# A routed block in which the next batch's token selection is done during the current batch

**Profiler page.** How to read it: one execution, slowest core, us unless ns; L and a number is a source line. 1 busy time by engine, 2 the same in 40 slices (tenths; PEclk the granted TensorE clock), 3 DMA queues, 4 the chain that set the end, 5 groups by cost and what they waited for, 6 DMA issues and landing times. The chain is left out here.

```text
span 9884.8 us, 111035 instructions
## 1 busy us (share of the span) xinstructions
PE 7301.2 (74%) x31008; PEld 4187.3 (42%) x31008; DVE 6513.3 (66%) x20184; ACT 2558.3 (26%) x3956; POOL 435.3 (4%) x321
## 2 busy tenths in 40 slices
PE   6999999978988999445606656656665579798596
PEld 1333333237954666333303333333333345565464
DVE  6777777731033666555499999999999558644201
ACT  3555555531011333111101111111111123222121
POOL 0000000000000000000000000000000034200202
PEclk8999999987565999667655665655565789998698
DMA  2222222211300000000000000000000000001123
GB/s 58 27 27 27 27 29 28 30 38 51 128 0 27 0 0 0 14 0 0 6 0 1 2 2 0 2 2 0 2 2 0 21 29 29 9 0 46 56 82 94
DMA packets 154035, 221.07 MB, mean 22 GB/s; under 512 B 41653, under 2 KB 108268, under 8 KB 151542
## 3 DMA queue, kind: packets, MB, share of 16 engines
q1 hardware_dynamic: 147574, 200.16, 8.7%
q0 software_dynamic: 6144, 16.79, 0.6%
HBM read 131.27 MB, written 34.47 MB: 17 GB/s over the span
## 5 line engine op out<-in xcount | busy, mean ns | idle before, releaser
L365 DVE TENSOR_REDUCE la_mx_half<-la_pM 128x1 f32<-128x512 f32 x2048 | 1329.2, 687 | 350.4 <-PE la_pM L568 345.8
L461 ACT ACTIVATE la_pt<-la_pS 128x1024 f32<-128x1024 f32 x1024 | 1024.2, 1025 | 799.4 <-PE la_pS L602 799.1
L568 PE MATMUL la_pM<-la_kS,la_qS 96*128 96x512 bf16 x2048 | 718.8, 390 | 39.8 <-DVE la_mx_half L365 19.9
L602 PE MATMUL la_pS<-la_qS,la_kS 99*128 99x512 bf16 x2048 | 612.0, 380 | 0.7
L616 PE MATMUL la_pO<-la_pt,la_v 128*17 128x512 f32 x4096 | 538.9, 598 | 0.0
L2141 PE MATMUL ds_ps<-ds_qm,ds_past 128*128 128x128 f32 x448 | 129.6, 441 | 520.8 <-issue 505.7
L1844 DVE SCALAR_TENSOR_TENSOR ds_states<-ds_states,ds_shrink,ds_update 128x256 f32<-128x256 f32 x1024 | 490.0, 478 | 0.0
L568 PEld LDWEIGHTS la_pM<-la_kS,la_qS 96*128 96x128 bf16 x2048 | 162.1, 97 | 750.2 <-DVE la_mx_half L365 672.5
L1838 DVE SCALAR_TENSOR_TENSOR ds_update<-ds_ks,ds_vs 128x256 f32 (+1 forms) x1024 | 426.5, 417 | 0.0
L1850 DVE TENSOR_REDUCE ds_peak<-ds_states 128x1 f32<-128x256 f32 x1024 | 421.9, 412 | 4.2 <-issue 4.1
L2058 PE MATMUL ds_ps<-ds_wqkv,ds_xnT 128*128 128x512 f32 (+1 forms) x512 | 323.8, 775 | 30.3 <-ACT ds_xnT L1930 30.3
(11 more groups left out here) (527 smaller groups left out, 14613.9 us busy)
## 6 DMA issues: line engine op xcount, KB each, us to landing
se_eW<-in_eW SPq DMA_DIRECT2D x32, 1024.0 KB, 6.7
se_eWg<-in_eWg SPq DMA_DIRECT2D x16, 1024.0 KB, 9.1
re_w<-in_re_w SPq DMA_DIRECT2D x16, 1024.0 KB, 9.5
la_qS<-la_qp SPq DMA_DIRECT2D x128, 96.0 KB, 2.7
la_kS<-la_kp SPq DMA_DIRECT2D x128, 96.0 KB, 3.1
mw_w<-in_mw_w SPq DMA_DIRECT2D x4, 2304.0 KB, 13.5
x_sb<-in_x SPq DMA_DIRECT2D x8, 1024.0 KB, 12.0
la_qS<-la_qp SPq DMA_DIRECT2D x128, 64.0 KB, 3.1
```

The source lines that it names most:

```text
L365: dve.tensor_reduce(mx_half[:, w // NPART, w % NPART // 8, w % 8 // 2, w % 2:w % 2 + 1], pM[:, bank, :], AX.X, ALU.max).then_inc(turn_take ...
L461: act.activation(pt[:, u % 4, :, :], pS[:, 2 * pr:2 * pr + 2, :], ACT.Exp).then_inc(p_ready, 1)
L568: pe.matmul(pM[:, bank, :], qS[0:QK_ROWS, place, t * P:(t + 1) * P], kS[0:QK_ROWS, place, half * HALF:(half + 1) * HALF], start=True, stop ...
L602: ins = pe.matmul(pS[:, 2 * pr + jj, :], kS[0:QK_ROWS + 3, place, kt * P:(kt + 1) * P], qS[0:QK_ROWS + 3, place, half * HALF:(half + 1) * ...
```

**Timings so far.**

| quantity | value |
|---|---|
| time, median of 3 runs (lowest to highest) | 9869.9 us (9866.57 to 9889.0) |
| the profiled execution: time, span | 9886.59 us, 9884.8 us |
| one batch of the stage, from its first row product (4110.47) to the next batch's (4199.15) | 88.68 us |
| in 4110.5 to 4199.1: TensorE busy, VectorE busy, ScalarE busy | 45.93, 48.52, 12.39 us |
| granted TensorE clock in that stretch | 0.71 |
| comparisons of one batch on VectorE, from the clearing of the counts to the ranks | 4114.15 to 4128.36 |

**Task.**

```python
def _L1_ffn_ref(x, w_router, W_qkv, W_out, g1, g2, W1, W2, W3):
    ...
    scores = x @ w_router
    _, idx = jax.lax.top_k(scores, CAP)              # CAP = 128 of 1024 tokens
    x_sel = jnp.take_along_axis(x, idx[:, :, None], axis=1)
    h = rmsnorm(x_sel, g1)
    qkv = (h @ W_qkv.T).reshape(Bq, CAP, 3, H, HD)
    q, k, v = jnp.moveaxis(qkv, 2, 0)
    att = jnp.einsum('bqhd,bkhd->bhqk', q, k) / math.sqrt(HD)
    ...                                              # causal mask, softmax
    o = jnp.einsum('bhqk,bkhd->bqhd', att, v).reshape(Bq, CAP, Dq)
    x_attn = o @ W_out.T
    h2 = rmsnorm(x_sel + x_attn, g2)
    x_ff = jax.nn.silu(h2 @ W1.T) * (h2 @ W2.T) @ W3.T
    x_proc = x_sel + x_attn + x_ff
    return x.at[jnp.arange(Bq)[:, None], idx].set(x_proc)
```

**Patch.**

`scored` is split into `normalise` and `scores`, the ranking into `compare` (a few tiles at a time) and `select`. The selection of batch 0 and the scores of batch 1 are worked out ahead of the loop. In batch `b` VectorE then does the comparisons of batch `b + 1` in four pieces and its selection, and the normalising and scores of batch `b + 2`. The row, the gathered tokens and the transposed `sel` share the eighth PSUM bank in turn; the gather of batch `b + 1` stands on TensorE between the first two feed-forward products and the transposes of `ff`. The buffer `next_score` and the copy from it are gone.

```diff
 # VectorE, in batch(b, ahead)
-                    link(dve.tensor_copy(score[:, :], next_score[:, :]))
-                    dve.wait_ge(s["row_ready"], (b + 1) * NHALF)
-                    link(dve.memset(count[:, :, :], 0.0))
-                    for t in range(TB):
...
                     dve.wait_ge(s["xs_psum"], b + 1)
-                    link(dve.tensor_copy(xs[:, :], ps[:, 2, 0:D]))
+                    dve.tensor_copy(xs[:, :], ps[:, 7, 0:D]).then_inc(s["xs_taken"], 1)
+                    dve.wait_ge(s["xs_taken"], b + 1)
                     mean_square(xs[:, :], 0)
                     dve.wait_ge(s["rs_ready"], b * 2 + 1)
                     dve.tensor_scalar(h[:, :], xs[:, :], rs[:, 0:1], None, ALU.mult).then_inc(s["h_ready"], 1)
-                    if not last:
-                        scored(b + 1, link)
+                    if ahead > 0:
+                        compare(b + 1, range(0, 3), link)
                     dve.wait_ge(s["qkv_psum"], b + 1)
...
                     dve.tensor_copy(v[:, :], ps[:, 6, 0:D]).then_inc(s["kv_ready"], 1)
+                    if ahead > 0:
+                        compare(b + 1, range(3, 6), link)
...
                     dve.tensor_tensor(a[:, :, :], a[:, :, :], top[:, :].unsqueeze(2).to_broadcast([CAP, NH, CAP]), ALU.subtract).then_inc(s["a_ready"], 1)
+                    if ahead > 0:
+                        compare(b + 1, range(6, 7), link)
                     dve.wait_ge(s["e_ready"], b + 1)
                     link(dve.tensor_reduce(total[:, :], a[:, :, :], AX.X, ALU.add))
                     link(dve.reciprocal(total[:, :], total[:, :]))
+                    if ahead > 0:
+                        compare(b + 1, range(7, 8), link)
                     dve.wait_ge(s["o_psum"], b + 1)
...
+                    if ahead > 0:
+                        select(b + 1, link)
                     dve.wait_ge(s["attn_psum"], b + 1)
...
                         dve.tensor_tensor(ff[:, f:f + w], gate[:, f:f + w], ps[:, 2 + n, 0:w], ALU.mult).then_inc(s["ff_ready"], 1)
+                    if ahead > 1:
+                        normalise(b + 2, link)
                     dve.wait_ge(s["down_psum"], b + 1)
                     dve.tensor_tensor(delta[:, :], delta[:, :], ps[:, 6, 0:D], ALU.add).then_inc(s["delta_ready"], 1)
+                    if ahead > 1:
+                        scores(b + 2, link)
...
 # VectorE, ahead of and around the loop
-                scored(0, link)
-                with hinted(dve, 0, B - 1) as b:
-                    batch(b)
-                batch(B - 1, last=True)
+                for b in range(2):
+                    normalise(b, link)
+                    scores(b, link)
+                    if b == 0:
+                        compare(0, range(TB), link)
+                        select(0, link)
+                with hinted(dve, 0, B - 2) as b:
+                    batch(b, 2)
+                batch(B - 2, 1)
+                batch(B - 1, 0)
 # ScalarE: the row copies of batch b + 1 first, the copies of selT after gained(0)
-                        act.activation(row[:, half * HALF:(half + 1) * HALF], ps[:, half, :], ACT.Copy).then_inc(s["row_ready"], 1)
+                        act.activation(row[:, half * HALF:(half + 1) * HALF], ps[:, 7, :], ACT.Copy).then_inc(s["row_ready"], 1)
...
+                def batch(b, ahead):
+                    if ahead:
+                        rows(b + 1)
...
 # TensorE
+                def rows(b, first=False):
                     for half in range(NHALF):
                         pe.wait_ge(s["spread_ready"], b * TB + (half + 1) * 4)
-                        pe.matmul(ps[:, half, :], ones[:, :], spread[:, 4 * half:4 * half + 4, :].rearrange("p t q -> p (t q)"),
+                        if half:
+                            pe.wait_ge(s["row_ready"], b * NHALF + 1)
+                        elif not first:
+                            pe.wait_ge(s["xs_taken"], b)
+                        pe.matmul(ps[:, 7, :], ones[:, :], spread[:, 4 * half:4 * half + 4, :].rearrange("p t q -> p (t q)"),
                                   start=True, stop=True).then_inc(s["row_psum"], 1)
+
+                def gather(b):
                     for t in range(TB):
                         pe.wait_ge(s["sel_ready"], b * TB + t + 1)
-                        ins = pe.matmul(ps[:, 2, 0:D], sel[:, t, :], xn[:, t, :], start=(t == 0), stop=(t == TB - 1))
+                        ins = pe.matmul(ps[:, 7, 0:D], sel[:, t, :], xn[:, t, :], start=(t == 0), stop=(t == TB - 1))
                     ins.then_inc(s["xs_psum"], 1)
...
+                def batch(b, ahead):
+                    if ahead:
+                        rows(b + 1)
...
+                    pe.wait_ge(s["x_done"], b * TB)
                     turn_h(0)
...
                     ins.then_inc(s["qkv_psum"], 1)
+                    for n in range(2):
+                        if n:
+                            pe.wait_ge(s["selT_ready"], b * 2 + 1)
+                        elif ahead:
+                            pe.wait_ge(s["row_ready"], (b + 2) * NHALF)
+                        else:
+                            pe.wait_ge(s["xs_taken"], b + 1)
+                        for t in range(4 * n, 4 * n + 4):
+                            ins = pe.transpose(ps[:, 7, (t % 4) * P:(t % 4 + 1) * P], sel[:, t, :], k.ident[:, :])
+                        ins.then_inc(s["selT_psum"], 1)
...
                     ins.then_inc(s["up_psum"], 1)
+                    pe.wait_ge(s["selT_ready"], (b + 1) * 2)
+                    if ahead:
+                        gather(b + 1)
                     pe.wait_ge(s["ff_ready"], (b + 1) * 2)
```

More of the change, by code:

```diff
@@ L1442, in routed_block @@
         minus_half, keep, offset = sb("minus_half", [P, 1]), sb("keep", [P, NT]), sb("offset", [P, NT])
-        xn, prod, score, next_score, spread = sb("xn", [P, TB, D]), sb("prod", [P, TB, D]), sb("score", [P, TB]), sb("next_score", [P, TB]), sb("spread", [P, TB, P])
+        xn, prod, score, spread = sb("xn", [P, TB, D]), sb("prod", [P, TB, D]), sb("score", [P, TB]), sb("spread", [P, TB, P])
         row, hits, ties, count, rank = sb("row", [P, T]), sb("hits", [P, T]), sb("ties", [P, P]), sb("count", [P, 3, TB]), sb("rank", [P, TB])
@@ L1452, in routed_block @@
         ps = mem.enter_context(nc.psum_tensor("rb_ps", [P, 8, HALF], F32))
-        names = ("weights_in", "spread_ready", "row_psum", "row_ready", "sel_ready", "xs_psum", "selT_psum", "selT_ready", "ms_ready", "rs_ready",
+        names = ("weights_in", "spread_ready", "row_psum", "row_ready", "sel_ready", "xs_psum", "xs_taken", "selT_psum", "selT_ready", "ms_ready", "rs_ready",
                  "h_ready", "hT_psum", "hT_ready", "qkv_psum", "q_ready", "kv_ready", "s_psum", "a_ready", "e_ready", "aT_psum", "aT_ready", "o_psum",
@@ L1479, in _, with normalise @@
                 dve.wait_ge(s["weights_in"], 16 * len(loads))
-                def scored(b, link):
+                def normalise(b, link):
                     dve.wait_ge(s["xs_psum"], b)
@@ L1486, in scored, with scores, compare, select @@
                     link(dve.tensor_tensor(prod[:, :, :], xn[:, :, :], router[:, :].unsqueeze(1).to_broadcast([P, TB, D]), ALU.mult))
-                    link(dve.tensor_reduce(next_score[:, :], prod[:, :, :], AX.X, ALU.add))
+                def scores(b, link):
+                    link(dve.tensor_reduce(score[:, :], prod[:, :, :], AX.X, ALU.add))
+                    dve.wait_ge(s["row_psum"], b * NHALF)
                     for t in range(TB):
-                        dve.tensor_scalar(spread[:, t, :], k.ident[:, :], next_score[:, t:t + 1], None, ALU.mult).then_inc(s["spread_ready"], 1)
-                def batch(b, last=False):
+                        dve.tensor_scalar(spread[:, t, :], k.ident[:, :], score[:, t:t + 1], None, ALU.mult).then_inc(s["spread_ready"], 1)
+                def compare(b, tiles, link):
+                    if 0 in tiles:
+                        dve.wait_ge(s["row_ready"], (b + 1) * NHALF)
+                        link(dve.memset(count[:, :, :], 0.0))
+                    for t in tiles:
+                        mine, own = score[:, t:t + 1], slice(t * P, (t + 1) * P)
+                        if t > 0:
+                            link(dve.tensor_scalar(hits[:, 0:t * P], row[:, 0:t * P], mine, None, ALU.is_ge, ALU.add, accum_out=count[:, 0, t:t + 1]), wait=False)
+                        link(dve.tensor_scalar(hits[:, t * P:T], row[:, t * P:T], mine, None, ALU.is_gt, ALU.add, accum_out=count[:, 1, t:t + 1]), wait=False)
+                        link(dve.scalar_tensor_tensor(ties[:, :], row[:, own], mine, before[:, :], ALU.is_equal, ALU.mult, accum_out=count[:, 2, t:t + 1]))
+                def select(b, link):
+                    link(dve.tensor_tensor(rank[:, :], count[:, 0, :], count[:, 1, :], ALU.add))
+                    link(dve.tensor_tensor(rank[:, :], rank[:, :], count[:, 2, :], ALU.add))
```

(43 more changed lines are left out.)

**Outcome.** Run time went down by 1.1%.

The kernel took 9764.9 us (median of 4 runs, 9760.55 to 9781.75) against 9870.8 us of the kernel before (4 runs): a ratio of 0.9892, with a 95% interval of 0.9875 to 0.991. That is 106 us less; 9735 us, 136 us less than the median of before, had been forecast, with a range of 9705 to 9765 us. The profiled execution took 9781.75 us, with a span of 9780.0 us, so its span is 104.8 us shorter than before's.

What follows compares the result with a forecast made beforehand. Each batch was taken as one serial chain, falling from 88.7 to about 68.5 us; eight batches save about 160 us, with 24 us remaining and 9 us added ahead of the loop: net 133 us, 9737, said as 9735 us, range 9705 to 9765.

Steps and rivals of the forecast that it cites:

- the ranking's way off the chain: Head of each batch but the first: 23.7 us leave the chain; about 14 us of ranking, in four pieces, should fit into waits.
- The total: Whole loop: a batch falls from 88.7 to about 68.5 us; eight batches save about 160 us, net 133 us.
- ahead of the first batch: Ahead of the loop: the first selection, 24 us, remains, and normalising and scoring batch 1 adds 9 us.
- the clock: TensorE in each batch: idling less, it may win about 1 us at a higher clock.
- The transposes of h: After the score row's products: one bank for both halves delays these transposes by an estimated 2 to 3 us.
- The gather: On TensorE where only 1.72 us was spare: 5.46 us of work costs the chain 2 to 4 us.
- The scores: Between delta and the final additions: the score's reduction and spreading, 2.29 + 1.66 us, cost 3 us.
- The projections: After the projections in each batch: their results no longer wait about 3 us for the spreading.
- The rival: Waits in each batch: pieces end later than their waits; wholly on the chain, about 9,895 us; slower by over 0.3%: 0.02.

**Why the prediction came near, and what it mis-sized.**

**The main cause.** The gain is the ranking's way off the chain. Before, the selected rows were copied 23.90 us after the last addition of the batch ahead; after, 0.24 us. With all of the next batch's comparisons put in one place, ahead of the wait for the projections, 8.4 us a batch returned to the chain, and the kernel took 9808.7 us against 9764.9. Even so it was 64 us faster than before, so that run shows the worth of the four pieces, and the timelines show the 23.66 us as a whole. The comparisons cost what they did; in four pieces they hardly hold up anything.

**The total.** A fall from 88.7 to about 68.5 us a batch was forecast; it was 71.86 us, 3.4 more, and that is most of the distance between 106 us measured and the 135 or so forecast. The terms of the forecast themselves, each at the middle of its range, add up to 19.2 us less (23.7 + 3 + 1 - 2.5 - 3 - 3), so 69.5 us a batch; the 68.5 us took the costs near their lower ends. The median of 9764.9 us lies within the stated range, 9705 to 9765 us, by 0.1 us, and two of the four runs lie above it: that it came to lie within is luck. The direction, and the ranking's way off the chain, are not. Outside the loop the forecast held: 33 us were said to lie ahead of the first batch, and 34.4 us were measured from the first row product to the first copy of selected rows. The last two batches, the first of them without normalising and scoring for a later batch and the second without ranking too, took 66.97 and 61.41 us.

**The step that failed: the clock.** A TensorE that idles less was to win about 1 us a batch at a higher clock. It did idle less, but its clock was no higher: in the stage it was busy for 369.2 of 706.9 us before, at a mean granted clock of 0.71, and for 372.9 of 595.2 us after, at 0.70. The stretches at full clock only lay elsewhere. TensorE won time in places: the gather took 3.62 us in place of 5.46, the last feed-forward product 3.05 in place of 4.69, the attention scores 3.70 in place of 5.74 in five of eight batches. But the product of attention and values, 3.92 us before, took 6.85 us in six of eight batches, with a granted clock of 0.50 (1.2 GHz) over the transposes and the product of the fifth batch, where it was read; the stretch from the mask to the normalised output grew by 2.48 us on average. The product lies wholly on the chain, while the faster scores won little, because the mask then waited for VectorE's comparisons: from the scaled queries (qT) to the mask only 0.63 us went. With the 1.64 us that the last feed-forward product won, these come to a loss of about 0.2 us a batch in place of the gain of 1 us. The slow product and the mask that waits both hang together with where the comparisons stand: one tile of them moved from the wait for the scores to the wait for the exponential brought that product to about 3.76 us in seven of eight batches and the kernel to 9744.7 us.

The Trainium skill's page "TensorE: Matmul & The Clock Gate" says in its Part 1, "The HAM clock gate", that "the default state is throttled, and activity releases the throttle". The traces agree as to the levels, 0.50 and 1.00, and as to the fall, which came while TensorE idled. As to the release they show both: with one tile of comparisons moved, the clock rose behind 3.40 us of transposes, to 0.95 over the product with the values; in the fifth batch of the change as made it stayed at 0.50 although TensorE was busy for 10.29 of 10.30 us.

What decides whether the clock is back in time for this product is not settled. Over the transposes just ahead of it the clock was low in the fast cases too: 0.53 in the second batch of the kernel before and 0.50 with one tile moved. It is not the length of the idle stretch ahead of it: with 5.2 us of added products in that stretch, all at full clock, the idle time was about 5 us in place of 10.3, and the product still took 6.85 us in five of eight batches and the kernel 9762.2 us.

**The transposes of h** were said to be delayed 2 to 3 us by the one bank for both halves of the score row; it was 3.75. With a second bank for the second half alone, 2.23 us of it went, and the kernel took 9734.2 us. The remainder, 1.5 us, is the row products themselves, which now stand between the copy of the selected rows and these transposes: at the lower clock (0.50) they took 2.04 and 2.07 us, where the two took 1.98 us together before, ahead of the copy. This term was too low.

**The gather** between the feed-forward products was said to cost 2 to 4 us. It took 3.62 us on TensorE, of which 1.72 us had been idle time before, and the last product behind it ran 1.64 us faster, so that the feed-forward as a whole grew by 0.13 us only. By itself the gather thus cost 1.90 us, just under the term; the rest of the difference is the clock's.

**The scores**, whose reduction and spreading now stand ahead of the final additions, were put at 3 us and cost 3.56. TensorE makes four output tiles, then stands 2.23 us until the first addition frees a bank, and afterwards the last additions come 0.85 us apart behind its slower products.

**The projections** no longer wait for the spread scores: 3 us forecast, 2.50 measured.

**The rival** of the forecast, that the pieces end later than the waits they stand in, holds for one piece of four: the three tiles beside the attention scores, by about 1.3 us a batch.

**What to carry to other kernels.**

Work that stands at the head of a loop's chain, and depends only on data that is there earlier, can be cut into pieces the size of the waits of the batch ahead; here about 14 us of comparisons a batch vanished almost wholly. Size each piece by the wait as it will be after the change: the stretches at full clock may lie elsewhere, and then the wait that a piece was cut for is shorter than the profile of before shows, as here, where the attention scores took 3.70 us in place of 5.74 in five of eight batches. And count the price of the shared buffer: the one bank that two halves shared cost 2.2 us a batch, while another bank stood free at that moment.

**What the runs showed of the hardware that was not expected.**

The same 16 small products (32 instructions in the trace, 128x16 each) took 3.7 to 4.0 us or 6.85 us, at a granted clock of 0.95 and 0.50 where it was read, and a small shift of another engine's work moved most batches of the loop from one to the other: with one tile of VectorE's comparisons moved, so that the mask started 1.3 us earlier, seven of eight were fast. Nor did more work on TensorE help by itself: clock 1.00 through 5.2 us of added products, 0.90 in the 5 us of idle time behind them, and then 0.50 for the 10.4 us of the transposes and the product with the values, in which TensorE was busy for 10.25 us.
